# An attention and expert kernel on one core: a reordered opening, another order in the first pass, and no constant products in TensorE's tail

## The chip, the cores and the metric

One core of a Trainium2 chip runs the whole program. The metric is device time in microseconds; three runs of the kernel before gave 376.47, 375.18 and 373.44 (median 375.18). Beside them stands one profiled execution, from which all rows come.

## The reference

Four residual blocks on x (1024 rows of 128), with a context of 6404 rows of 128:

```
x = x + softmax(LN(x) @ ctx.T) @ ctx                       # exact cross attention
x = x + ffn(LN(x))                                         # relu FFN, up to 3 steps, top-512 mask
x = x + LN(linear_attention(LN(x), ctx, mask) @ dense_w + dense_b)
x = x + experts(LN(x))                                     # 16 experts, top 4, and a shared one

# linear attention, 16 heads of depth 8
qh, kh, vh = LN(q @ wq), LN(k @ wk), LN(v @ wv)            # gamma, beta
q' = relu(qh) + eps;  k' = (relu(kh) + eps) * mask
att = q' (k'.T vh) / (q' . sum k' + eps)
```

## The kernel before

Rows of x lie in columns: x, y and their kin are tiles of 128 partitions x 1024, worked in two halves of 512 (`NH` = 2), so that each half fills a bank of PSUM. The context is 50 tiles of 128 rows and a last one of 4 (`VT`, `TILES`). Each engine has its own program written out by hand, with semaphores between them; there is no planner, so what stands first in an engine's program runs first.

*Opening* (0 to 16 us). TensorE centres the two halves of x (`one(... center[:], x ...)`, L1054), ScalarE squares, TensorE forms the variance with `mean_w`, ScalarE takes logarithm and exponential for the inverse root (L561 to L566), VectorE refines it and writes y (L766 to L769). ScalarE rounds y to `y_hi` (L629); VectorE subtracts to get `y_lo`. GpSimd fills the constants. The short last tile of the context goes through the whole path ahead of the pass, difference, rounding (L591), copy (L594), projection and squares; after it come `y_hi` and the first group.

*First pass* (16 to 86 us): ten groups of five tiles, two groups to a turn of a loop. For each group ScalarE rounds the differences that TensorE made (`differ`, L1082, banks 4 and 5) to `c_hi` (L591) and copies them to `e` (L594) for GpSimd, which forms `c_lo` (L464). TensorE's eight rough products of a group (`rough`, L1102, banks 0 to 3 in pairs) wait for `c_hi`; VectorE reduces each to row maxima (L806) and merges them per group (L809). Between the rough products TensorE projects the tiles to keys and values (`project`, L1091, banks 6 and 7, a pair of tiles to a bank); ScalarE copies a pair out to z (L598), which frees the bank, and squares its four parts (L604). ScalarE's order in a turn is written as two strings: p is a pair with its copy and four squares, d a rounding with its copy.

```
for step in ("ppdp", "ppd")[u]:
```

*Second pass* (86 to 232 us): exact scores in three products per half, exponentials, weighted sums. The sum of the exponentials becomes the denominator by a product with `mean_w`. While the denominator is prepared, TensorE adds up key-value products (`add_kv`, L1195).

*Tail*. The FFN (232 to 276 us) is followed by the linear attention and its norms (276 to 323 us): products with `w_q`, with `kv_b` and `k_den` (L1054), transposes (L1302), regrouping transposes (L1312, copied out by ScalarE at L711), the dense product, variance, then centring of x and its variance again, and the gate. Between these `keep_busy(bank, n)` issues n constant products of 512 columns whose result nobody reads: 14, 8, 1, 6, 18 and 8. Then come the experts (323 to 368 us).

Of the kernel before, what the change touches and what calls it, by code (L numbers as in the profile page):

```python
# [19 lines left out]
F32 = mybir.dt.float32  # L20
# [53 lines left out]
def build(nc, t):  # L74
    ctx = ExitStack()
    with ctx:
# [58 lines left out]
        pmax = sb("pmax", [P, SLOTS, LT])  # L135
# [46 lines left out]
        diff = e[:, :, 0:GC]  # L182

# [63 lines left out]
        y_split = sem("y_split")  # L247
        diff_ready = sem("diff_ready")
# [175 lines left out]
        def _(pool):  # L424
# [4 lines left out]
            filled = ((ident, 0.0), (head_mask, 1.0), (lower, 1.0), (upper, 1.0), (mean_w, 1.0 / P), (eps5, EPS5), (eps6, EPS6),  # L429
# [31 lines left out]
            def low(u, width, col, count):  # L461
                pool.wait_ge(diff_copied, count)
                pool.sem_inc(waited, 1)
                g.tensor_tensor(c_lo[:, col], diff[:, u, 0:width], c_hi[:, col].bitcast(F32), ALU.subtract)\  # L464
                 .then_inc(diff_lo, 1)

            low(1, P, slice(VT * P, TILES * P), 2)
            with pool.Fori(0, ITERS) as i:
                for u in range(SLOTS):
                    low(u, GC, bass.ds(i * (SLOTS * GC) + u * GC, GC), i * SLOTS + u + 3)  # L470
# [51 lines left out]
        def _(act):  # L522
# [24 lines left out]
            def layer_norm(k, mid, var, eps, bias=None, sems=ln_main, link=link):  # L547
# [3 lines left out]
                def squares(j):  # L551
                    act.wait_ge(mid_s, nth + j + 1)
                    if bias is None:
                        a.activation(ln_sq[:, half(j)], ps[:, mid + j, :], ACT.Square).then_inc(sqd_s, 1)
                    else:
                        a.activation(ln_sq[:, half(j)], ps[:, mid + j, :], ACT.Square, bias=bias[:]).then_inc(sqd_s, 1)

                def root(j):
                    act.wait_ge(var_s, nth + j + 1)
                    r = ln_r[:, half(j)]  # L560
                    link(a.activation(r, ps[:, var + j, :], ACT.Ln, bias=eps[:]))  # L561
# [9 lines left out]
                for step, j in apart if k in (1, 3, 5) else together:  # L571
                    step(j)
# [10 lines left out]
            layer_norm(0, 0, 2, eps5)  # L583


            def high(u, width, dst, count):
                act.wait_ge(diff_ready, count)
                full = width == GC
                src = ps[:, 4:6, 0:HC] if full else ps[:, 4, 0:width]
                out = dst.rearrange("p (b c) -> p b c", b=2) if full else dst  # L590
                a.activation(out, src, ACT.Identity, bias=ident[:, 0:1]).then_inc(diff_hi, 1)  # L591
                act.wait_ge(diff_lo, count)
                out = diff[:, u, :].rearrange("p (b c) -> p b c", b=2) if full else diff[:, u, 0:width]
                a.activation(out, src, ACT.Identity, bias=ident[:, 0:1]).then_inc(diff_copied, 1)  # L594

            def projections(bank, tiles, n, count, freed, squared):
                act.wait_ge(kvp_ready, count)
                a.activation(z[:, tiles(0, n), 0:2 * P], ps[:, 6 + bank, 0:n * 2 * P].rearrange("p (t c) -> p t c", t=n),  # L598
                             ACT.Copy).then_inc(kvp_free[bank], 1)
                act.wait_ge(stats, squared)  # L600
# [9 lines left out]
            def body(i, last):  # L610

                q_at = 0
                for u in range(SLOTS):
                    for step in ("ppdp", "ppd")[u]:
                        if step == "d" and last and u == 1:
                            pass
                        elif step == "d":
                            high(1 - u, GC, c_hi[:, bass.ds((i * SLOTS + u + 1) * GC, GC)], i * SLOTS + u + 3)
                        else:
                            bank, nth = q_at % 2, q_at // 2  # L620
                            projections(bank, tiles_at(i * BODY + 2 * q_at), 2, i * PAIRS + q_at + 2 + KVP_CREDIT,
                                        i * (3, 2)[bank] + nth + 2 + bank, i * 4 * PAIRS + 4 * q_at + 3)
                            q_at += 1
# [111 lines left out]
        def _(dve):  # L735
# [14 lines left out]
            def layer_norm(k, mid, var, eps, out, bias=None, halves=range(NH), sems=ln_main, link=link):  # L750
# [5 lines left out]
                for j in halves:  # L756
                    r, sq, o = ln_r[:, half(j)], ln_sq[:, half(j)], out[:, half(j)]
                    dve.wait_ge(start_s, nth + j + 1)
                    if bias is not None:
                        link(v.scalar_tensor_tensor(o, ps[:, mid + j, :], bias[:], r, ALU.add, ALU.mult))  # L760
                    elif k == 3:
                        link(v.tensor_tensor(o, ps[:, mid + j, :], r, ALU.mult))
                    else:

                        scale = y_scale[:] if k == 0 else -0.5
                        link(v.scalar_tensor_tensor(o, ps[:, mid + j, :], scale, r, ALU.mult, ALU.mult))  # L766
                    dve.wait_ge(rst_s, nth + j + 1)
                    link(v.scalar_tensor_tensor(sq, ps[:, var + j, :], eps[:], sq, ALU.add, ALU.mult))
# [5 lines left out]
            link(v.memset(row_max[:], -3.0e38))  # L774
# [17 lines left out]
            layer_norm(0, 0, 2, eps5, y)  # L792
# [9 lines left out]
            def maxima(u, width, count):  # L802
# [615 lines left out]
```

## Time and profile before

| | |
|---|---|
| median of 3 runs | 375.18 us (373.44 to 376.47) |
| profiled execution, its own time | 369.76 us |
| its span, first to last instruction | 368.0 us |
| mean granted TensorE clock | 0.991 |
| busy share of the span | TensorE 93%, VectorE 75%, ScalarE 65%, GpSimd 32% |
| opening / first pass / second pass | 16 / 70 / 146 us |
| FFN / linear attention / experts | 44 / 46 / 45 us |

Busy time is the union of an engine's instructions. Matmuls overlap and their ends are modelled, so a busy TensorE need not be at its peak; the distance between the starts of successive products tells its pace. One product of fp32 operands is two records in the trace. A granted clock of 1.00 is 2.4 GHz, 0.50 is 1.2 GHz. In timeline rows the bracket gives the idle time of the engine just before, and what ended it.

### The profile page before, as it was taken

How to read it: one execution, taken by the hardware profiler on the slowest of the kernel's cores; microseconds unless marked ns; L12 is line 12 of the kernel's file. 1: busy time of each engine (PE TensorE's matmuls, PEld its weight loads, DVE VectorE, ACT ScalarE, POOL GpSimd, SP SyncE). 2: the span in 40 equal slices, each digit the busy share in tenths (PEclk: the TensorE clock that was granted, in tenths of full speed). 3: DMA queues.
4: the chain of work that ended last, by engine and by line, in shares of the span. 5: the costliest groups of instructions: out<-in, count | busy, mean ns of one | idle time of the engine just before them, and what ended most of it. 6: DMA issues, size and time to landing. Idle time of an engine off the chain costs nothing.

```text
span 368.0 us, 5397 instructions
## 1 busy us (share of the span) xinstructions
PE 340.8 (93%) x1452; PEld 246.0 (67%) x1452; DVE 274.7 (75%) x471; ACT 238.8 (65%) x575; POOL 117.7 (32%) x108
## 2 busy tenths in 40 slices
PE   5598898899999999999999999999998799799996
PEld 2376676675788888888888888644655385477663
DVE  3789899995998888888888898870497834784223
ACT  3788988988787787788788787364354345653120
POOL 5211131132473472476962562000000000004761
PEclk9789999999999999999999999999999999999999
DMA  4111211356033033134033000000000200008911
GB/s 131 36 37 37 71 36 36 92 190 215 2 108 107 0 107 108 63 107 151 19 107 106 1 14 0 2 1 0 0 2 5 64 0 3 0 7 197 236 27 57
DMA packets 10602, 22.82 MB, mean 62 GB/s; under 512 B 2084, under 2 KB 3240, under 8 KB 10584
## 3 DMA queue, kind: packets, MB, share of 16 engines
q1 hardware_dynamic: 10144, 22.44, 20.3%
q10 hardware_dynamic: 440, 0.16, 0.2%
q8 instruction: 8, 0.13, 0.2%
q14 instruction: 10, 0.08, 0.1%
HBM read 15.32 MB, written 0.59 MB: 43 GB/s over the span
## 4 chain that ended last, share of the span: by engine, by line
PE 70%; ACT 12%; DVE 11%; issue 4%; ACTq 1%; POOL 1%; DVEq 0%; POOLq 0%
PE ps L1054 10%; PE ps L1167 6%; PE ps L1161 6%; PE ps L1159 6%; PE ps L1168 6%; PE ps L1160 6%; PE ps L1169 6%; PE ps L1357 4%; ACT junk L604 4%; DVE pmax L806 3%; PE ps L1102 3%; ACT z L598 2%; PE ps L1091 2%; PE ps L1222 2%; PE ps L1338 2%
## 5 line engine op out<-in xcount | busy, mean ns | idle before, releaser
L830 DVE TENSOR_TENSOR e_lo<-ps,e_hi 128x512 fp32r<-128x512 f32 (+1 forms) x102 | 69.9, 685 | 17.9 <-ACT ps L646 17.8
L645 ACT ACTIVATE e_hi<-ps 128x512 fp32r<-128x512 f32 (+1 forms) x102 | 60.6, 594 | 28.8 <-PE ps L1161 28.2
L833 DVE TENSOR_TENSOR e_sum<-ps,e_sum 128x512 f32<-128x512 f32 (+1 forms) x102 | 69.3, 679 | 0.0
L806 DVE TENSOR_REDUCE pmax<-ps 128x1 f32<-128x640 f32 (+1 forms) x80 | 61.7, 821 | 5.8 <-PE ps L1102 5.5
L646 ACT ACTIVATE ps<-ps 128x512 f32<-128x512 f32 (+1 forms) x102 | 60.7, 595 | 0.0
L1102 PE MATMUL ps<-c_hi,y_hi 128*128 (+2 forms) x160 | 50.0, 395 | 7.7 <-ACT c_hi L591 5.6
L518 POOL TENSOR_TENSOR e<-z 128x512 f32<-128x512 f32 x15 | 19.1, 1294 | 118.3 <-DMA z<-share_rows 112.9
L1102 PEld LDWEIGHTS ps<-c_hi,y_hi 128*128 128x128 f32 x160 | 27.9, 195 | 22.0 <-issue 9.0
L1161 PE MATMUL ps<-y_hi,w_lo 128*128 128x512 f32 x102 | 40.7, 399 | 0.0
L1159 PE MATMUL ps<-y_hi,w_hi 128*128 128x512 f32 x102 | 40.4, 396 | 0.0
L1160 PE MATMUL ps<-y_lo,w_hi 128*128 128x512 f32 x102 | 40.2, 394 | 0.0
L1167 PE MATMUL ps<-e_hi,cn_hi 128*128 128x512 f32 x100 | 39.7, 397 | 0.3 <-DVE e_lo L830 0.2
L1168 PE MATMUL ps<-e_lo,cn_hi 128*128 128x512 f32 x100 | 39.7, 397 | 0.0
L1169 PE MATMUL ps<-e_hi,cn_lo 128*128 128x512 f32 x100 | 38.8, 388 | 0.0
L489 POOL TENSOR_TENSOR cn_lo<-c_in,cn_hi 128x640 fp32r<-128x640 f32 x10 | 15.8, 1576 | 61.9 <-ACT cn_hi L652 61.9
L464 POOL TENSOR_TENSOR c_lo<-e,c_hi 128x640 f32 (+1 forms) x11 | 16.0, 1450 | 58.5 <-ACT e L594 58.5
L604 ACT ACTIVATE junk<-z 128x128 f32 (+1 forms) x102 | 30.3, 298 | 3.1
L1091 PE MATMUL ps<-w_kv,c_in 128*128 128x256 f32 x102 | 31.7, 393 | 0.0
L1038 DVE TENSOR_TENSOR z<-ps,c_in 128x512 f32<-128x512 f32 x16 | 11.0, 691 | 21.5 <-PE ps L1338 17.3
L727 ACT ACTIVATE c_in<-ps 128x512 f32<-128x512 f32 x18 | 10.6, 596 | 21.7 <-PE ps L1338 21.7
L1159 PEld LDWEIGHTS ps<-y_hi,w_hi 128*128 128x128 f32 x102 | 19.1, 188 | 5.1 <-issue 0.5
L1167 PEld LDWEIGHTS ps<-e_hi,cn_hi 128*128 128x128 f32 x100 | 18.7, 187 | 5.6 <-DVE e_lo L830 1.1
(225 smaller groups left out, 629.3 us busy)
## 6 DMA issues: line engine op xcount, KB each, us to landing
z<-share_rows SPq DMA_DIRECT2D x16, 256.0 KB, 7.6
c_in<-in_ctxT SPq DMA_DIRECT2D x10, 320.0 KB, 2.9
w_hi<-c_hi SPq DMA_DIRECT2D x10, 320.0 KB, 2.5
w_lo<-c_lo SPq DMA_DIRECT2D x10, 320.0 KB, 3.1
c_in<-in_ctx SPq DMA_DIRECT2D x10, 320.0 KB, 3.5
wm<-in_wmT SPq DMA_DIRECT2D x1, 768.0 KB, 5.6
wp<-in_wpT SPq DMA_DIRECT2D x1, 768.0 KB, 6.4
e<-in_e_win SPq DMA_DIRECT2D x1, 576.0 KB, 3.9
```

The lines of the kernel that those rows point to most:

```text
L645: a.activation(e_hi[rows, buf, half(j)], bank, ACT.Exp)
L646: a.activation(bank, bank, ACT.Exp).then_inc(e_ready, 1)
L806: v.tensor_reduce(pmax[:, u, m:m + 1], ps[:, bank:bank + 2, 0:width], AX_XY, ALU.max)\
L830: v.tensor_tensor(e_lo[rows, buf, half(j)], bank, e_hi[rows, buf, half(j)].bitcast(F32), ALU.subtract).then_inc(p_ready, 1)
L833: v.tensor_tensor(e_sum[rows, half(j)], bank, e_sum[rows, half(j)], ALU.add)\
L1102: ins = mm(ps[:, bank + b, 0:width], w, c_hi[:, bass.ds(col, width)], start=True, stop=True)
L1159: mm(out, hi, y_hi[:, half(j)], start=True, stop=False)
L1160: mm(out, hi, y_lo[:, half(j)], start=False, stop=False)
L1161: mm(out, lo, y_hi[:, half(j)], start=False, stop=True).then_inc(s_ready, 1)
L1167: mm(out, hi, e_hi[rows, buf, half(j)], start=False, stop=False)
L1168: mm(out, hi, e_lo[rows, buf, half(j)], start=False, stop=False)
L1169: mm(out, lo, e_hi[rows, buf, half(j)], start=False, stop=stop).then_inc(p_free, 1)
```

## The change

- TensorE: five products of 128 columns with `mean_w` as soon as that tile is filled (GpSimd fills it first now), and 24 with `ones_r` ahead of the first pass; their result is not read. The halves of the first layer norm lie in banks 0, 1 and 2, 3 (`gap=2`), so that the first rough product needs the first half alone. The last tile's difference goes to bank 7, and the first group's difference comes ahead of the last tile's projection.
- ScalarE: the first group is rounded first, then `y_hi` by halves around its copy, then the last tile's work. In the pass, a pair's copy (p) and its squares (s) are steps of their own, and d comes ahead of a pair's squares.
- GpSimd: `y_lo` and two columns of z made from the mask, which VectorE made before.
- VectorE: maxima of all ten groups are kept apart in a larger `pmax` and merged by one reduction at the end; its loop is written out.
- The denominator's product of the first half follows that half's last weighted sums, not those of both halves.
- `keep_busy` and its 55 products are gone.
- `variance` is given its bank; apart from the first norm the banks are as before.

```diff
-            filled = ((ident, 0.0), (head_mask, 1.0), (lower, 1.0), (upper, 1.0), (mean_w, 1.0 / P), (eps5, EPS5), (eps6, EPS6),
+            filled = ((mean_w, 1.0 / P), (ident, 0.0), (head_mask, 1.0), (lower, 1.0), (upper, 1.0), (eps5, EPS5), (eps6, EPS6),
...
+            for j in range(NH):
+                pool.wait_ge(y_high, j + 1)
+                g.tensor_tensor(y_lo[:, half(j)], y[:, half(j)], y_hi[:, half(j)].bitcast(F32), ALU.subtract)\
+                 .then_inc(y_split, 1)
+            low(diff_last, slice(VT * P, TILES * P), 3)
+            g.tensor_tensor(z[:, :, 2 * P], mask[:], mask[:], ALU.mult)
+            g.tensor_copy(z[:, :, 2 * P + 1], mask[:]).then_inc(mask_set, 1)
...
+            def high_last():
+                act.wait_ge(kvp_ready, 1 + KVP_CREDIT)
+                a.activation(c_hi[:, VT * P:TILES * P], ps[:, 7, 2 * P:3 * P], ACT.Identity, bias=ident[:, 0:1])
+                a.activation(diff_last, ps[:, 7, 2 * P:3 * P], ACT.Identity, bias=ident[:, 0:1]).then_inc(diff_copied, 1)
...
-                    for step in ("ppdp", "ppd")[u]:
+                    for step in ("pspdsps", "pspds")[u]:
...
-            high(1, P, c_hi[:, VT * P:TILES * P], 1)
-            projections(1, lambda m, n: slice(VT + m, VT + m + n), 1, 1 + KVP_CREDIT, 2, 1)
-            for j in range(NH):
+            def round_y(j):
                 act.wait_ge(ln_out, j + 1)
                 a.activation(y_hi[:, half(j)], y[:, half(j)], ACT.Copy).then_inc(y_high, 1)
-            high(0, GC, c_hi[:, 0:GC], 2)
+
+            round_diff(c_hi[:, 0:GC], 2)
+            round_y(0)
+            copy_diff(0, 2)
+            round_y(1)
+            high_last()
+            projections(1, last_tile, 1, 1 + KVP_CREDIT)
+            square_sums(1, last_tile, 1, 2, 1)
...
-            for j in range(NH):
-                dve.wait_ge(y_high, j + 1)
-                v.tensor_tensor(y_lo[:, half(j)], y[:, half(j)], y_hi[:, half(j)].bitcast(F32), ALU.subtract)\
-                 .then_inc(y_split, 1)
-
-            link(v.tensor_tensor(z[:, :, 2 * P], mask[:], mask[:], ALU.mult))
-            link(v.tensor_copy(z[:, :, 2 * P + 1], mask[:]))
...
-                dve.wait_ge(pass1_free, count * LT + LT + 2)
-                v.tensor_tensor(row_max[:], row_max[:], pmax[:, u, :], ALU.max).then_inc(pmax_set, 1)
-                dve.wait_ge(pmax_set, count + 1)
...
+            for group in range(GROUPS):
+                maxima(LC if group == GROUPS - 1 else HC, group)
+            dve.wait_ge(pass1_free, GROUPS * LT + 2)
+            v.tensor_reduce(row_max[:], pmax[:].rearrange("p g m -> p m g"), AX_X, ALU.max).then_inc(pmax_set, 1)
...
+            def warm(n, tile):
+
+                for _ in range(n):
+                    one(ps[:, 6, 0:P], tile[:], tile[:])
+
+            pe.wait_ge(const0, 1)
+            warm(5, mean_w)
             pe.wait_ge(const0, N_CONST)
...
+                        if u == 0 and not last and m == 1:
+                            pe.wait_ge(ln_out, NH)
+                        elif u == 0 and not last and m == LT // NH:
+                            pe.wait_ge(y_high, NH)
...
-            differ(1, 0, P, 16, 1)
-            for j in range(NH):
-                variance(0, j, 2)
+            pe.wait_ge(c_in_s[1], 16)
+            one(ps[:, 7, 2 * P:3 * P], minus_c0[:], c_in[:, 1, 0:P], diff_ready)
+            for j in range(NH):
+                variance(0, j, 2 * j + 1)
+            for part in range(2):
+                differ(0, part, 16, 1)
             pe.wait_ge(centred, 4)
             project(1, 0, 1, 0, 1, True)
-            for part in range(2):
-                differ(0, part, HC, 16, 2)
-            pe.wait_ge(y_high, NH)
+            pe.wait_ge(consts, 6)
+            warm(24, ones_r)
+            pe.wait_ge(y_high, 1)
...
-            weigh(cnl_hi[:], cnl_lo[:], slice(0, VR), 0, 2 * VT, True)
-            for j in range(NH):
+            for j in range(NH):
+                weigh_half(j, cnl_hi[:], cnl_lo[:], slice(0, VR), 0, 2 * VT, True)
                 pe.wait_ge(e_free, 2 * TILES + 3 + j)
                 one(ps[:, 6 + j, :], mean_w[:], e_sum[:, half(j)], den_ready)
...
-            keep_busy(0, 14)
...
-                    keep_busy(2, 8)
...
-                    keep_busy(3, 1)
...
-            keep_busy(3, 6)
...
-            keep_busy(2, 18)
...
-                    keep_busy(5, 8)
```

## Rows read from the trace of the kernel before

**Rows 1.** Windows view; columns: stretch, length, busy time by engine, clock, DMA.

```profile
9.80:13.10 3.30, 0.03 (x1) 0.00 (x0) 3.04 (x5) 3.21 (x8) 0.00 (x0) 1.00 0.36 99
16.00:20.60 4.60, 4.57 (x13) 4.04 (x14) 2.76 (x5) 1.63 (x6) 1.54 (x1) 0.50 0.00 0
275.50:277.50 2.00, 0.00 (x0) 0.00 (x0) 1.93 (x6) 0.00 (x0) 0.00 (x0) 1.00 0.00 0
```

**Rows 2.** Timeline of the opening; columns: start, length, engine, line, operation.

```profile
3.99 3.46 PE L1054 MATMUL ps<-x,center 128*128 128x512 f32 x4 [3.99 <-POOL minus_c L442]
...
7.51 1.89 PE L1054 MATMUL ps<-z,mean_w 128*128 128x512 f32 x4
...
11.53 0.69 DVE L769 SCALAR_TENSOR_TENSOR y<-z,y 128x512 f32<-128x512 f32 x1
...
12.39 0.35 ACT L591 ACTIVATE c_hi<-ps,ident 128x128 fp32r<-128x128 f32 x1
...
13.70 0.69 DVE L769 SCALAR_TENSOR_TENSOR y<-z,y 128x512 f32<-128x512 f32 x1
...
13.97 1.13 ACT L629 ACTIVATE y_hi<-y 128x512 fp32r<-128x512 f32 x2
...
16.03 0.90 PE L1102 MATMUL ps<-c_hi,y_hi 128*128 x2 [1.10 <-ACT c_hi L591]
```

**Rows 3.** The chain that ended last, two pieces early in the first pass.

```profile
16.92 0.85 PE ps L1091 x2
...
23.36 0.43 PE ps L1091 x2
```

**Rows 4.** Timeline of one turn of the first pass, and its end.

```profile
59.04 0.58 PE L1102 MATMUL ps<-c_hi,y_hi 128*128 x2 [1.23 <-ACT c_hi L591]
...
59.65 6.17 DVE L806 TENSOR_REDUCE pmax<-ps 128x1 f32<-128x640 f32 x8 [0.70 <-PE ps L1102]
...
60.91 0.60 ACT L598 ACTIVATE z<-ps 128x512 f32 x1 [1.44 <-PE ps L1091]
...
63.23 0.70 PE L1082 MATMUL ps<-c_in,minus_c 128*128 128x320 f32 x2
...
64.71 0.77 ACT L591 ACTIVATE c_hi<-ps,ident 128x640 f32 x1
...
65.72 0.56 PE L1102 MATMUL ps<-c_hi,y_hi 128*128 x2 [0.34 <-ACT c_hi L591]
...
66.07 0.58 ACT L598 ACTIVATE z<-ps 128x512 f32 x1
...
72.57 0.56 PE L1102 MATMUL ps<-c_hi,y_hi 128*128 128x320 f32 x2 [1.03 <-ACT c_hi L591]
...
79.57 6.02 DVE L806 TENSOR_REDUCE pmax<-ps 128x1 f32<-128x644 f32 x8
```

**Rows 5.** TensorE's timeline behind the second pass.

```profile
234.14 3.51 PE L1195 MATMUL ps<-z 128*128 128x130 f32 x30
```

**Rows 6.** Timeline of the linear attention and its norms.

```profile
282.99 3.85 PE L1054 MATMUL ps<-cn_hi,ones_r 128*128 128x512 f32 x14
...
287.03 1.10 PE L1054 MATMUL ps<-e_sum,kv_b 128*128 128x512 f32 x2 [0.20 <-DVE k_den L975]
...
294.96 1.07 DVE L995 SCALAR_TENSOR_TENSOR y<-ps,e 128x512 f32<-128x512 f32 x1
...
296.62 1.91 PE L1302 MATMUL ps<-ident,y 128*32 128x128 f32 x16
...
302.86 0.60 ACT L711 ACTIVATE z<-ps 128x512 f32<-128x512 f32 x1 [1.71 <-PE ps L1312]
...
304.26 1.88 PE L1054 MATMUL ps<-z,w_dense 128*128 128x512 f32 x4
...
307.47 4.77 PE L1054 MATMUL ps<-cn_hi,ones_r 128*128 128x512 f32 x18
...
312.08 1.02 PE L1054 MATMUL ps<-x,center 128*128 128x512 f32 x2
```

More of the change, by code:

```diff
@@ L570, in layer_norm @@
                 apart = (squares, 0), (root, 0), (squares, 1), (root_square, 0), (root, 1), (root_square, 1)
-                for step, j in apart if k in (1, 3, 5) else together:
-                    step(j)
+                for action, j in apart if k in (1, 3, 5) else together:
+                    action(j)
             act.add_instruction(mybir.InstLoadActFuncSet(name=nc.get_next_instruction_name(), act_func_set_id=LN_EXP_SET,
@@ L748, in _, with layer_norm @@
             link = chain_on(dvc)
-            def layer_norm(k, mid, var, eps, out, bias=None, halves=range(NH), sems=ln_main, link=link):
+            def layer_norm(k, mid, var, eps, out, bias=None, halves=range(NH), sems=ln_main, link=link, gap=1):
                 ln_sq, ln_r = ln_scratch(k)
@@ L1060, in centre, with variance @@
                 one(ps[:, mid + j, :], center[:], x[:, half(j)], ln_mid)
-            def variance(k, j, var, sems=ln_main):
+            def variance(k, j, bank, sems=ln_main):
                 nth = NH * k if sems is ln_main else 0
                 pe.wait_ge(sems[1], nth + j + 1)
-                one(ps[:, var + j, :], mean_w[:], ln_scratch(k)[0][:, half(j)], sems[2])
+                one(ps[:, bank, :], mean_w[:], ln_scratch(k)[0][:, half(j)], sems[2])
             pe.sem_inc(kvp_ready, KVP_CREDIT)
@@ L1073, in _, with differ @@
                 pe.wait_ge(x_in[j], 16)
-                one(ps[:, j, :], center[:], x[:, half(j)], ln_mid)
-            def differ(u, part, width, loaded, count):
+                one(ps[:, 2 * j, :], center[:], x[:, half(j)], ln_mid)
+            def differ(u, part, loaded, count):
                 if part == 0:
@@ L1081, in differ @@
                     pe.wait_ge(diff_copied, count)
-                ins = mm(ps[:, 4 + part, 0:width], minus_c0[:], c_in[:, u, part * HC:part * HC + width],
-                         start=True, stop=True)
-                if part == 1 or width == P:
+                ins = mm(ps[:, 4 + part, 0:HC], minus_c0[:], c_in[:, u, part * HC:part * HC + HC], start=True, stop=True)
+                if part == 1:
                     ins.then_inc(diff_ready, 1)
@@ L1117, in body @@
                         if step == "d" and not (last and u == 1):
-                            differ(1 - u, part, HC, i * 16 + 32, i * SLOTS + u + 3)
+                            differ(1 - u, part, i * 16 + 32, i * SLOTS + u + 3)
                             part += 1
@@ L1161, in scores, with weigh_half @@
                     mm(out, lo, y_hi[:, half(j)], start=False, stop=True).then_inc(s_ready, 1)
+            def weigh_half(j, hi, lo, rows, buf, unit, stop):
+                pe.wait_ge(p_ready, unit + j + 1)
+                out = ps[:, 4 + j, :]
+                mm(out, hi, e_hi[rows, buf, half(j)], start=False, stop=False)
+                mm(out, hi, e_lo[rows, buf, half(j)], start=False, stop=False)
+                mm(out, lo, e_hi[rows, buf, half(j)], start=False, stop=stop).then_inc(p_free, 1)
             def weigh(hi, lo, rows, buf, unit, stop):
                 for j in range(NH):
-                    pe.wait_ge(p_ready, unit + j + 1)
-                    out = ps[:, 4 + j, :]
-                    mm(out, hi, e_hi[rows, buf, half(j)], start=False, stop=False)
-                    mm(out, hi, e_lo[rows, buf, half(j)], start=False, stop=False)
-                    mm(out, lo, e_hi[rows, buf, half(j)], start=False, stop=stop).then_inc(p_free, 1)
-            pe.wait_ge(y_split, NH)
+                    weigh_half(j, hi, lo, rows, buf, unit, stop)
             pe.wait_ge(wt_in[0], 32)
@@ L1203, in _ @@
                 add_kv(1 + j)
-                variance(1, j, 6)
+                variance(1, j, 6 + j)
             add_kv(3)
@@ L1249, in _ @@
             for j in range(NH):
-                variance(2, j, 0)
+                variance(2, j, j)
             pe.wait_ge(tied, 1)
@@ L1272, in _ @@
                 for j in range(NH):
-                    variance(2, j, 0, again)
+                    variance(2, j, j, again)
                 pe.wait_ge(again[4], NH)
-            def keep_busy(bank, n):
-                for _ in range(n):
-                    one(ps[:, bank, :], ones_r[:], cn_hi[:, 0, 0:HALF])
             for j in range(NH):
@@ L1285, in _ @@
                 add_kv(8 + j)
-                variance(3, j, 6)
-            keep_busy(0, 14)
+                variance(3, j, 6 + j)
             for j in range(NH):
```

95 lines of the change are left out of this document (50 added, 45 removed).

## The prediction

> **What bounds the kernel now.** I read the busy time by stage first, in the table above and in the stretches of the windows view, then the timeline of the opening and of one turn of the first pass, then the chain of waits, then TensorE's rows in the tail. No engine bounds the whole. In the second pass (86 to 232 us) TensorE streams without a break, and the change leaves that pass alone, so nothing is won or lost there. The three places that it edits are each bound by something else.
>
> In the opening everything waits for the first layer norm. The first rough product starts at 16.03 [rows 2], although the first half of y is ready at 12.22 (11.53 + 0.69): ScalarE first rounds, copies and squares the last tile, rounds both halves of y, and only then rounds the first group. TensorE's clock also matters here. Between 9.8 and 13.1 TensorE does nothing; the granted clock, 1.00 there, is 0.50 from 16.0 to 20.6 [rows 1], that is 1.2 instead of 2.4 GHz. Two records of a projection take 0.85 us at that level and 0.43 us after it [rows 3]. The very first products are slow too: four records of 512 columns in 3.46 us against four in 1.89 [rows 2], so the durations show the lower level where the clock column has no entry yet.
>
> In the first pass VectorE's 16 reductions of a turn (two groups) are 16 x 0.771 = 12.34 us (eight in 6.17), and ScalarE's work is 5 pairs at 1.90 (two of them from 60.91 to 64.71) and 2 roundings with their copies at 1.36 (64.71 to 66.07): 12.2 us. The turn takes 13.53 (59.04 to 72.57) [rows 4]. Neither floor is met, because each group starts with a wait in a ring: PE waits 1.23 for c_hi, then ScalarE waits 1.44 for the first projection pair, and VectorE 0.70 for the first product. The rounding of the next c_hi stands behind the squares of the pair before it; this is what ends last.
>
> In the tail, short steps pass from engine to engine. TensorE looks busy there only because of the 55 constant products.
>
> **The change, part by part.** *Opening, up to the first rough product.* The five small products with mean_w start when GpSimd's first fill is done, ahead of the centring product at 3.99, which waits for x; the forecast takes them to be over by then. If they bring the higher level forward, the second half's two centring records take 0.43 each instead of 0.86, and variance and everything after it come 0.75 earlier, the rest going to x's arrival (bounds: 0 if the level rises no sooner, 1.7 if all four records are at the higher level) [rows 2]. ScalarE is then through with the norm at 12.39 - 0.75 = 11.64, rounds the first group (0.68), then the first half of y (0.57, half of 1.13), and TensorE may start 0.2 later: 13.1 instead of 16.03. Before that it has the 24 products with ones_r. They are in no row; the nearest are 30 products of 130 columns in 3.51 [rows 5], 0.117 each, so 2.8 us. They follow the norm's products, through at 9.8 - 0.75, and the four difference records that now come first (two in 0.70, overlapping [rows 4], some 1.1 for four): 10.2 to 13.0, just hidden. If each cost as much as a product of 512 columns (4.77/18 = 0.27 [rows 6]), they would end at 16.7 and the whole of the 2.9 be gone; the row with nearly their width decides. What they buy is that TensorE has no stretch like 9.8 to 13.1, so I take the higher level from here on.
>
> *First group.* Rough product 1 waits for both halves of y (14.39 - 0.75 = 13.64), the reductions start at 13.1 + 0.61 = 13.7. ScalarE now does the copy, the other half of y and the last tile's work inside this group, until about 15.9 (12.9 + 0.7 for the copy; y's half, ready at 13.64, to 14.2; three short copies at 0.35 and two squares at 0.3); its first pair and half a pair more (1.90 + 0.6), then the next rounding at 18.4 and, 1.01 later (64.71 to 65.72), group 1's first product at 19.4 [rows 4]. VectorE is busy with group 0 till 13.7 + 6.17 = 19.9, so this backlog costs next to nothing. The two y_lo subtractions and the two small mask columns leave VectorE for GpSimd, which idles here; the last tile's c_lo behind them is due only when the next copy wants its slot at about 19. Nothing waits for y_lo before the second pass. The added waits in TensorE's loop (for ln_out, for y_high) are met from the second turn on.
>
> *Turns after that.* With t = 0 at the first product: pair 0 is copied at 1.87 as now, its squares, then pair 1's copy from 3.77 to 4.37. The rounding may follow at once but needs the difference products, issued at 63.23 (4.19) and through at 4.8. It starts at 4.8 instead of 5.67, so VectorE runs on without a hole into the second half. ScalarE: copy and pair 1's squares (1.3) to 7.46, pairs 2 and 3 to 11.26, pair 4's copy to 11.86, the second rounding, and the next turn's first product 1.01 later at 12.87, say 12.8; the floor is 12.34, the old turn 13.53 [rows 4]. The left-over squares fall into the 1.44 that ScalarE waited before. The merge of the maxima of each group goes too, but VectorE's waits stood behind c_hi, so it counts for nothing by itself; one reduction over 80 values at the end takes its place.
>
> *Sum of the pass.* From the rounding at 18.4 ScalarE needs 1.36, squares 1.3, two pairs 3.8 and a copy 0.6 to the next rounding, and 1.01 more to group 2's first product: 26.5. Three turns: 64.9. The last turn has no second rounding and runs at VectorE's pace: 64.9 + 0.6 + 6.17 + 6.02 = 77.7, against 79.57 + 6.02 = 85.59 now [rows 4]: **-7.9**. Bounds: at the reductions' floor 13.7 + 80 x 0.771 = 75.4, -10.2; with the old turns and only the start gained, 7.9 - 4 x 0.7, -5.1.
>
> *After the second pass.* The denominator's first product moves between the halves of the last tile. But TensorE then has 30 products from 234.14 to 237.65 [rows 5] that end just as the next step needs it, so an earlier denominator meets a busy engine: 0, at best -1.
>
> *Tail.* Most constant products end before their successor's operand is there. Two lots don't: eight run on past the operand of the second transposes (VectorE done 296.03, transposes 296.62: 0.5), six past that of the dense product (ScalarE done 303.46, product 304.26: 0.7), and the single one between two batches is itself 0.25 [rows 6]. Together **-1.4**. The price is the clock. With the fillers gone, TensorE has no work from 282.99 + 0.3 (the modelled end of the variance) to 287.03, and from 307.8 to 312.08: 3.7 and some 4 us, both longer than the 3.3 us of 9.8 to 13.1 after which the clock came down. Against that stands a pause of 2.0 us, from 275.5 to 277.5, through which the clock stayed at 1.00 [rows 1]. Both new pauses are longer than either, so I let the clock fall in each. Then the four records with kv_b and k_den that ScalarE waits for take 0.86 each, +1.7, and after the second pause the second half's centring and variance, again four records, +1.7; by then TensorE has done enough slow work that the level returns, as it did at 20.6 [rows 1, 3]. Together **+3.4** (bounds 0 and 14.5, below).
>
> The Trainium skill has a rule against this part: "TensorE: Matmul & The Clock Gate", section "Why this matters for your kernels", says to avoid idle gaps between bursts of matmuls, as the clock then goes back to its half level. By that rule the clock falls at both pauses, and the sum is the one above. The trace agrees: 1.00 up to 13.1, 0.50 from 16.0 [rows 1].
>
> **The rivals.** *The clock holds in the tail.* The 2.0 us pause speaks for it, the 3.3 us one against. It gives -7.9 - 1.4 = -9.3, 365.9; with one fall of the two, 367.6.
>
> *The pass keeps its old pace*, because ScalarE's new order only moves its wait, or the clock falls in the opening all the same and group 0's steps take 1.39 instead of 0.77 for a good part of 7 us. Either takes about 2.9 of the 7.9 back: -7.9 + 2.9 - 1.4 + 3.4 = -3.0, 372.2. For it: TensorE idles anyway till the first operand, and the ring's links remain; against: both floors are 1.2 below the old turn.
>
> *Slower: TensorE stays at the lower level through the tail.* Place: from 287 to the expert products at 322.6. Its work there that others wait for is four transposing batches at 1.9 [rows 6] and some sixteen records of 0.43 (the kv, dense, variance and centring products): 7.6 + 6.9 = 14.5, and that much is added. -7.9 - 1.4 + 14.5 = +5.2, 380.4. It decides from the point where the work between two waits is too thin, even when doubled, to bring the level back; more than 9.3 us so lost makes the kernel slower. For it: half of that stage would be waiting; against: each slow product also fills its pause.
>
> **How the numbers follow.** The profiled execution took 369.76 us (span 368.0), the median of the three runs is 375.18; the sum consists of differences in device time, which I carry to the median as they stand: 375.18 - 7.9 - 1.4 + 3.4 = **369.3**. Chances: forecast 0.42; clock holds, wholly or once, 0.26; old pace or cold opening 0.19; slower 0.08; nothing of note changes 0.05. About 1% (3.8 us) is what a measurement can tell from no change. The forecast and the first rival lie beyond it except for the forecast's upper edge: faster 0.66; same 0.25 (that edge, the old pace, no change); slower 0.09. The range goes from a pass near its floor with a clock that holds once, 364, to the old pace with some more lost in the tail, 375.
>
> **What would show it.** In the profile after: the first rough product near 13.1 and none of the first group's reductions apart by more than 0.8; the granted clock 1.00 from the opening through the pass; turns of about 12.8; the last reduction ending near 77.7; c_hi rounded ahead of the squares, and PE's wait for it gone. In the tail, pauses of 3.7 and 4 us, a granted clock of 0.50 behind each, and records of 0.86 there. Wrong would be: a rough product that waits for the 24 products, turns of 13.5, a clock of 1.00 through the tail, or 0.50 up to the experts.

## The result, and the profile after

The changed kernel takes 375.00 us at the median of 21 runs (372.59 to 375.83); the kernel before, run beside it, 376.27 (369.93 to 377.30). The ratio is 1.0062 with an interval of 1.0032 to 1.0092: no change that matters, where 369.3 was forecast. The kernel before spreads with its mean granted clock (0.991 in its shortest runs, 0.967 to 0.973 in its longest), and as the comparisons leave out runs over 1.5% above a kernel's shortest, a ratio sets a kernel against the runs of before below some 375.4 us; medians over all runs stand beside it here.

The profiled execution of after took 374.07 us (span 372.3, mean clock 0.944), 4.3 more than that of before. First the timeline of its opening (start, length, engine, line, operation), against [rows 2]:

```profile
4.05 3.26 PE L1073 MATMUL ps<-x,center 128*128 128x512 f32 x4 [0.17 <-POOL minus_c L444]
...
7.37 1.89 PE L1073 MATMUL ps<-z,mean_w 128*128 128x512 f32 x4
...
10.41 2.98 PE L1073 MATMUL ps<-ones_r 128*128 128x128 f32 x24
...
12.26 0.78 ACT L596 ACTIVATE c_hi<-ps,ident 128x640 fp32r<-128x640 f32 x1
...
14.01 0.55 PE L1127 MATMUL ps<-c_hi,y_hi 128*128 x2 [0.62 <-ACT y_hi L653]
```

The order is the one forecast, and the first rough product comes 2.0 us sooner, at 14.01 instead of 16.03, not the forecast 2.9. The variance product moved by only 0.14 (7.37 for 7.51), where the products with `mean_w` were given 0.75. Behind it VectorE's timeline of the first pass, against [rows 4]:

```profile
27.46 12.63 DVE L828 TENSOR_REDUCE pmax<-ps 128x1 f32<-128x640 f32 x16 [0.27 <-PE ps L1127]
40.33 8.48 DVE L828 TENSOR_REDUCE pmax<-ps 128x1 f32<-128x640 f32 x11 [0.24 <-PE ps L1127]
...
53.17 24.98 DVE L828 TENSOR_REDUCE pmax<-ps 128x1 f32<-128x640 f32 x32 [0.26 <-PE ps L1127]
78.19 0.30 DVE L834 TENSOR_REDUCE row_max<-pmax 128x8 f32<-128x80 f32 x1
```

A turn is 12.87 (40.33 - 27.46) and 12.84 us, sixteen reductions almost without a hole, and the last reduction ends at 78.15 (53.17 + 24.98) instead of 85.59: 7.4 of the forecast 7.9. The lead is 7.7 us where the FFN's product with `wc2` starts (253.63 for 261.36). Then it melts. The windows view (stretch, length, busy time with counts of PE, PEld, DVE, ACT and POOL, granted clock, DMA), cut where the clock changes, shows where:

```profile
252.00:256.00 4.00, 3.96 (x20) 2.28 (x18) 1.69 (x5) 1.13 (x4) 0.00 (x0) 0.98 0.02 4
256.00:266.00 10.00, 10.00 (x29) 5.61 (x28) 7.08 (x19) 2.24 (x5) 0.00 (x0) 0.50 0.00 0
266.00:283.00 17.00, 11.21 (x53) 7.52 (x51) 11.37 (x24) 8.45 (x14) 0.00 (x0) 1.00 0.01 3
283.00:290.00 7.00, 5.72 (x7) 2.47 (x8) 4.58 (x10) 1.32 (x2) 0.00 (x0) 0.51 0.27 84
290.00:300.20 10.20, 7.79 (x65) 6.36 (x63) 5.81 (x9) 5.33 (x7) 0.00 (x0) 1.00 0.00 0
300.30:307.00 6.70, 5.92 (x12) 2.62 (x12) 0.00 (x0) 1.97 (x3) 0.00 (x0) 0.50 0.01 2
307.10:310.40 3.30, 0.88 (x2) 0.05 (x1) 1.77 (x3) 3.17 (x6) 0.00 (x0) 1.00 0.00 0
310.50:317.30 6.80, 4.95 (x6) 1.68 (x6) 3.93 (x6) 1.84 (x4) 0.00 (x0) 0.50 0.00 0
317.30:320.70 3.40, 1.74 (x5) 0.40 (x3) 2.14 (x3) 2.67 (x5) 0.00 (x0) 1.00 0.00 0
320.80:330.90 10.10, 9.19 (x30) 7.83 (x31) 8.46 (x38) 4.75 (x8) 0.00 (x0) 0.50 0.00 0
```

In before's profile the same work, from 232 to 323 us, ran at 1.00 throughout:

```profile
232.00:276.00 44.00, 42.60 (x171) 23.61 (x169) 26.80 (x48) 20.15 (x35) 0.00 (x0) 1.00 0.00 1
```

So there are four stretches at 1.2 GHz behind 283 instead of the two forecast, and one at 256 in the FFN, which the change does not touch. And one loss has nothing to do with the clock: TensorE's branch over the skipped FFN steps. First VectorE's verdict and TensorE's next product in the timeline of after, then the branch itself, from the view of its line (durations in ns, start in us), of after and of before:

```profile
270.66 0.15 DVE L953 TENSOR_SCALAR go_on<-fresh 128x1 int32<-128x1 f32 x1
...
274.82 1.12 PE L1073 MATMUL ps<-y,w_q 128*128 128x512 f32 x2 [3.60 <-issue]
```

```profile
L1294 PEldq COMPARE_BRANCH  x1: 3366/3366/3366, 271.4 to 271.4; - x1
```

```profile
L1259 PEldq COMPARE_BRANCH  x1: 433/433/433, 277.1 to 277.1; - x1
```

The 3.60 us of idle "issue" ahead of `w_q` are this branch. Both traces have, near it, a read of 16 KB by q8, one of the two DMA queues that carry instructions: in before at 272.48, 4.6 us ahead of the branch, in after at 272.33, inside it. The DMA view of after, from 271.4 to 274.8 (packets, MB, share):

```profile
q8 instruction: 1, 0.02, 1.6%
```

The running difference of the two profiles, after minus before: -7.4 at the end of the first pass, -7.7 at the FFN's product, -5.7 at the verdict (270.66 for 276.33; the stretch at 256 cost 2.1), -2.7 at `w_q` (the branch, 2.9), -2.7 at `kv_b` (284.28 for 287.03), -0.4 at the centring (311.66 for 312.08), +1.7 at the second gate batch (323.32 for 321.66), +4.3 at the end.

### The profile page after: what moved, and what is told of

Read it like the earlier page. It is cut to its first block, busy times and chain, and to the rows that moved or that the text cites. A ratio compares the mean times of both kernels' runs of the same rounds, so it can differ in the third digit from the quotient of the medians.

```text
span 372.3 us, 5263 instructions
## 1 busy us (share of the span) xinstructions
PE 345.4 (93%) x1431; PEld 248.3 (67%) x1431; DVE 272.0 (73%) x457; ACT 238.3 (64%) x575; POOL 121.1 (33%) x112
## 4 chain that ended last, share of the span: by engine, by line
PE 76%; ACT 11%; DVE 8%; issue 3%; POOL 1%; ACTq 0%; DVEq 0%; POOLq 0%
PE ps L1073 10%; PE ps L1199 6%; PE ps L1200 6%; PE ps L1194 6%; PE ps L1192 6%; PE ps L1193 6%; PE ps L1201 6%; PE ps L1380 4%; PE ps L1127 4%; PE ps L1116 4%; ACT junk L623 3%; PE ps L1359 3%; PE ps L1360 2%; PE ps L1361 2%; PE ps L1230 2%
## 5 line engine op out<-in xcount | busy, mean ns | idle before, releaser
L1127 PE MATMUL ps<-c_hi,y_hi 128*128 (+2 forms) x160 | 48.9, 387 | 3.8 <-ACT c_hi L596 2.2
L1116 PE MATMUL ps<-w_kv,c_in 128*128 128x256 f32 x102 | 30.8, 383 | 0.0
L1057 DVE TENSOR_TENSOR z<-ps,c_in 128x512 f32<-128x512 f32 x16 | 11.0, 691 | 23.3 <-PE ps L1361 15.8
```

Of the source, the lines that this page charges most:

```text
L1127: ins = mm(ps[:, bank + b, 0:width], w, c_hi[:, bass.ds(col, width)], start=True, stop=True)
```

## The experiments

Theories, as they are named below. A: the forecast's, that the opening gives some 7 us and the lack of the constant products brings the clock down in the tail and takes most of it back. C: the FFN's product with `wc2`, which has 32 rows only, lets the clock fall whatever the change does. J: the opening's additional products lengthen TensorE's program ahead of the branch, so that the branch's target is not at hand when the branch is taken.

**e0: the kernel before again.** No edit.

> The kernel before once more, for the granted clock of every run. If its times (369.9 to 377.3) are a matter of TensorE's clock, runs near 370 have a mean granted clock near 0.99 and runs near 376 one of some 0.96 to 0.97, with a stretch at 0.50 in the FFN, where the changed kernel has one too (255.9 to 266.1). If the spread comes from elsewhere (transfers, ScalarE), the clock is near 0.99 in all of them.

376.46 us (373.50 to 377.30, 4 runs), clocks 0.968 to 0.982; ratio 1.0108 (0.9983 to 1.0233) for one and the same program, which shows how far such a ratio can be trusted here. Its profile (374.7 us of span, clock 0.972) was at 0.50 from 15.8 to 22.6, 234.3 to 237.7, 305.9 to 309.4 and 326.4 to 333.2. So the spread of before is its clock; but the falls lay in the key-value products and the tail, not in the FFN. The profile on which the forecast rests had one such stretch, in the opening [rows 1].

**e1: the opening alone.** The changed kernel with the constant products of before put back.

```
+            keep_busy(0, 14)      # behind w_q; then 8, 1, 6, 18 and 8 as before
```

> The changed kernel with the 55 constant products put back where they were. Theory A (the falls of the clock behind 283 come from the missing fillers): 1.00 from 283 on, the linear attention takes its old time, and 5 to 7 us come back from the 375.0: 368 to 370, mean clock about 0.97, with the fall in the FFN (256 to 266) still there. Rival B (the tail's clock falls because the whole program now lies earlier, fillers or not): stretches of 0.50 behind 283 remain and the time is 373 to 376.

370.32 us (368.74 to 372.95 in all runs but one of 1908); ratio 0.9973 (0.9923 to 1.0022), by medians 5.7 below before (376.03). The time is 0.3 above A's range and far from B's; but A's "no fall behind 283" was wrong: the clock was at 0.50 at 257 and 271, and then, as B expects, from 298 to 305 and at 322. Against after the products are worth 4.7 us. The branch took 3506 ns here too.

**e2: the tail alone.** The kernel before without the 55 products.

```
-            keep_busy(0, 14)      # and the five other calls
```

> The kernel before without its 55 constant products, opening and first pass as before. Theory A: several stretches at 0.50 between 283 and 331 and 5 to 7 us more than the kernel before, 376 to 382. Rival B: the clock holds as in the profile of before, and the tail gains the 1.4 us of operands that were waited past: 1 us faster to equal.

379.43 us (379.11 to 380.73); ratio 1.0215 (1.0140 to 1.0291), by medians 3.4 above before. Behind the FFN the clock fell at 281, 291, 304 and, for long, at 315 (ahead of it at 14 and 233, near where it did in e0):

```profile
314.60:335.00 20.40, 15.54 (x34) 8.81 (x35) 13.26 (x42) 9.27 (x15) 0.00 (x0) 0.50 0.00 1
```

This is A: taken alone, the edit of the tail makes the kernel slower.

**e3: 128 rows in the FFN's product.** The changed kernel; `wc2` and `r1_b` get 96 rows of zeros more.

```
-        wc2 = sb("wc2", [CK, FULL])
+        wc2 = sb("wc2", [P, FULL])
```

> The changed kernel, but the six records that multiply r1_b by wc2 (32 rows of the array) get 128 rows, the other 96 of zeros: same columns, same time, same result. Theory C (the clock falls at 255.9 because these products fill a quarter of the array's rows): 1.00 through the FFN, w_q products some 4 to 5 us earlier (274.8 to about 270), total 370 to 371. Rival D (rows don't matter, only when the engine is busy): the fall at 256 stays and the time is that of the changed kernel, 374 to 375.5.

372.40 us (371.63 to 376.12), 2.6 under after and 1.4 over C's range: `w_q` started at 272.38 and not near 270, as the branch took 3786 ns. The fall at 256 is gone:

```profile
232.00:272.00 40.00, 34.09 (x127) 18.09 (x125) 23.28 (x47) 17.20 (x30) 0.00 (x0) 1.00 0.01 1
```

Another came at 272, where TensorE stands in the branch. Over all the profiles of this study, the five kernels with 128 rows had no fall from 252 us up to the branch; of the nine with 32 rows four had one (after, e1, e4, e9). That speaks for C, as something that 32 rows allow and do not force. But C's "whatever the change does" is not borne out: the four with a fall all have ScalarE's new order in the first pass, and the five without have the old one (before, e0, e2, e5, e7). So the change may have brought this fall by when it lets the product start; no run separates the two.

**e4: e1 without the 24 products.**

```
-            warm(24, ones_r)
```

> This is the new opening with the constant products of the tail back in (the kernel of e1), less the 24 products by ones_r ahead of pass 1. Two things are asked. (1) The jump over the skipped feed-forward steps. Theory J: the 24 products put 48 instructions more ahead of the branch in TensorE's program, so that the block that holds the branch's target is no longer fetched ahead of the verdict; without them, from the end of VectorE's verdict to the first w_q product is 1.1 us again (4.15 in e1), and the time falls by 3 us from that. Rival J': the wait is of the branch itself or of what w_q reads, and stays at 4 us. (2) The opening. If the 24 products carry the granted clock over the wait for y_hi, the level falls in pass 1 without them for some 7 us, which costs up to 3 us; if they don't, the first rough product comes at 13.1 to 13.5 us instead of 14.0 and pass 1 ends 0.5 us earlier. Theory J with the clock lost: 369 to 371; J with the clock kept: 366 to 367.5; J' with the clock lost: 372 to 374.

371.55 us (367.81 to 372.11); ratio 0.9981 (0.9929 to 1.0032). The branch is short again:

```profile
L1293 PEldq COMPARE_BRANCH  x1: 344/344/344, 273.8 to 273.8; - x1
```

But the clock is at 0.50 from 13.2 to 20.0, behind 3.35 us in which TensorE waited for `y_hi`, and the first reductions stand apart:

```profile
14.84 0.82 DVE L828 TENSOR_REDUCE pmax<-ps 128x1 f32<-128x640 f32 x1 [0.79 <-PE ps L1127]
16.23 0.82 DVE L828 TENSOR_REDUCE pmax<-ps 128x1 f32<-128x640 f32 x1 [0.56 <-PE ps L1127]
```

The last reduction ends at 80.96 (78.15 in after and 77.10 in e1, whose opening is the same). The 24 products do carry the clock over the wait, for 2.8 to 3.9 us, and the long branch takes a part of that back: by medians e4 is 1.2 above e1, and 0.5 above J's range for a lost clock. A short branch was not all, though. Two key-value products behind `w_q` TensorE stood still once more:

```profile
277.58 1.46 PE L1229 MATMUL ps<-z 128*128 128x130 f32 x6 [2.00 <-issue]
```

**e5: the kernel before with 24 products more.**

```
+            pe.wait_ge(consts, 6)
+            for _ in range(24):
+                one(ps[:, 6, 0:P], ones_r[:], ones_r[:])
             pe.wait_ge(y_high, NH)
```

> The kernel before with 24 more products by ones_r just ahead of the wait for y_hi, where TensorE waits anyway: nothing else is changed. Theory J (the program's length ahead of the branch decides whether the jump's target is at hand): from the verdict to w_q takes 4 us instead of 1.08, and the time is 3 us over that of before in runs of one granted clock, unless the products also save a fall of the clock in the opening (e0 had one at 15.8 to 22.6 us), which gives up to 2 us back; so 376 to 380 at the median. Rival J' (something else of the new opening, such as the moved halves of y or VectorE's order, delays w_q): 1.1 us from verdict to w_q, and 374 to 376.5.

379.33 us (375.55 to 382.76, 4 runs); ratio 1.0152 (1.0029 to 1.0274). The long branch came with the products, in a kernel that has nothing else of the change:

```profile
L1262 PEldq COMPARE_BRANCH  x1: 3821/3821/3821, 280.7 to 280.7; - x1
```

J', that something else of the opening delays `w_q`, falls. The profile was also at the lower level from 14.2 to 24.4 and the 24 products, started late, took 5.68 us there, so the time itself tells little.

**e6: several at once.** e1 with 128 rows, without the 5 products, and with 10 plain fp32 products of 512 columns for the 24.

```
-            warm(24, ones_r)
+            for _ in range(10):
+                one(ps[:, 6, :], center[:], x[:, half(0)])
```

> The new opening with the constant products of the tail, the 128 rows of the feed-forward product (e3), no 5 products by mean_w, and in place of the 24 products by ones_r 10 of 512 columns (center by x), about as long in time less 0.8 us but 20 instructions in place of 48. Theory J: the jump is at 1.1 us again; with the 128 rows the fall at 257 is gone too. From e1 (370.3): less 3 us for the jump and its idle time, less 1.5 to 3 for the falls at 257 and 271, so 364.5 to 367. If J fails: 368 to 369.

376.25 us (375.59 to 376.62): a miss by my own sizing. A plain fp32 product of 512 columns is two records of 0.43 us:

```profile
10.61 8.75 PE L1076 MATMUL ps<-x,center 128*128 128x512 f32 x20
```

So the first rough product came at 18.79. J's short branch did not come either (3606 ns), although there were fewer products: the program was not yet short enough, as e8 and e9 show.

**e7: ScalarE's old order.** e1 with d behind the squares.

```
-                    for step in ("pspdsps", "pspds")[u]:
+                    for step in ("pspsdps", "pspsd")[u]:
```

> The kernel of e1 with ScalarE's order within a turn of pass 1 as before: both projections with their square sums ahead of the rounding of the difference. My forecast's term: turns of 13.53 us instead of 12.85 at three pairs and so, over the four full turns, the last of VectorE's reductions ends 2.5 to 3.5 us later (81 us instead of 78.2); the time 372.5 to 374. Rival: the turn's 0.7 us come from VectorE, which no longer merges a maximum per group (0.3 us), and from GpSimd taking over y_lo, and the order is worth nothing: 370 to 371 with the last reduction at 78.2.

374.83 us (370.78 to 376.13), 4.5 over e1 by medians (ratio 1.0042, 0.9973 to 1.0111). VectorE's timeline of the pass:

```profile
29.10 6.17 DVE L828 TENSOR_REDUCE pmax<-ps 128x1 f32<-128x640 f32 x8 [0.89 <-PE ps L1127]
...
42.83 6.18 DVE L828 TENSOR_REDUCE pmax<-ps 128x1 f32<-128x640 f32 x8 [0.88 <-PE ps L1127]
...
70.05 12.33 DVE L828 TENSOR_REDUCE pmax<-ps 128x1 f32<-128x640 f32 x16 [0.68 <-PE ps L1127]
```

A turn is 13.73 (42.83 - 29.10) with a hole of 0.5 to 0.9 ahead of each group, although the merges and `y_lo` are off VectorE; reductions from first to last take 67.6 us (14.74 to 82.38), in e1 63.6 (13.55 to 77.10). The order alone is worth 4.1 us, the rival nothing.

**e8: e1 with 128 rows and a short warm-up.** Three plain products for the 24, three for the five.

```
-            warm(5, mean_w)
+            warm(3, mean_w)
...
-            warm(24, ones_r)
+            for _ in range(3):
+                one(ps[:, 6, :], center[:], x[:, half(0)])
```

> The new opening with the tail's constant products, the feed-forward product of 128 rows, and a shorter warm-up ahead of pass 1: 3 plain products of 512 columns (center by x, 0.87 us each at the upper level by e6) in place of the 24 by ones_r, and 3 in place of 5 by mean_w. TensorE's program is then 21 weight loads shorter ahead of the branch than the changed kernel's (2 more than e4's, whose branch took 0.34 us; e5 and e6, 9 more than e4, took 3.6 to 3.8). Theory J: the branch takes 0.3 to 0.5 us, and from e1 (370.3) the jump gives 3 us and the falls at 257 and 271 about 2: 364.5 to 366.5. Rival: the branch is short but the time comes back in front of kv_b, because VectorE's work and not TensorE's sets that stage: 367 to 369.

369.51 us (367.41 to 371.12); ratio 0.9938 (0.9891 to 0.9986). The branch took 344 ns, but the time missed J's forecast by 3 and came out near the rival's. In the opening the level rose only at 10.26 (6.68 in after), and the first rough product came at 15.55. And behind the branch the time did come back ahead of `kv_b`, but not by VectorE's work: one key-value product behind `w_q` TensorE stood still again.

```profile
274.33 1.89 PE L1234 MATMUL ps<-z 128*128 128x130 f32 x7 [2.15 <-issue]
```

**e9: the short warm-up in the changed kernel.** The same lines, nothing else.

> The changed kernel itself (no constant products in the tail, the 32-row product as it is) with only the shorter warm-up of e8. Theory J: the branch takes 0.3 to 0.5 us instead of 3.37 and w_q starts 2 to 3 us earlier; the time is 372 to 373.5 instead of 375.0, the clock's falls being as many as before. Rival (what is won at the branch is lost to one more fall of the clock, or w_q waits for y anyway): 374.5 to 376.

372.72 us (370.72 to 374.38), 2.3 under after by medians; ratio 1.0035 (0.9988 to 1.0083). The branch took 344 ns and `w_q` started at 271.87 instead of 274.82, as J has it. But here too TensorE stood still one key-value product later, so that `kv_b` started only 0.9 us sooner than in after (283.40 for 284.28):

```profile
274.97 1.05 PE L1231 MATMUL ps<-z 128*128 128x130 f32 x7 [1.87 <-issue]
```

The other 1.5 us of the profile's 2.4 came behind that, where from 283 on the clock was at 0.50 for 23.9 us in sum instead of 30.7.

**e10: e8 without the products by `mean_w`.**

```
-            pe.wait_ge(const0, 1)
-            warm(3, mean_w)
```

> The kernel of e8 without the products by mean_w that run ahead of the first product of the opening. My forecast gave them 0.75 us at the centring product by the upper level; the changed kernel's trace showed 0.8 us there or less, and e1's, whose level rose 2 us sooner, 1.0. If they are worth nothing: the time of e8 within 0.5 us. If they bring the level up sooner: 0.7 to 1.5 us slower than e8.

366.23 us (365.79 to 367.78, 4 runs); ratio 0.9880 (0.9772 to 0.9988). Both expectations missed: it is 3.3 faster than e8. The level rose at 7.08 without any such product. In the seven profiles with them it rose between 4.67 (e1) and 10.26 us (e8), median 6.68; in the seven without between 6.79 and 8.98, median 7.32. So they do not set it; a gain of some 0.6 us is not excluded. 1.4 of the 3.3 are in the opening (first rough product 14.16 for 15.55), the rest behind the branch: e10 does not stand still behind `w_q` as e8 did for 2.15 us, and was at 0.50 from 269.9 to 273.3, e8 from 273.1 to 279.9.

**e11: only two lots of constant products.** e10 with the 14 and the 18 alone.

```
-                    keep_busy(2, 8)
...
-                    keep_busy(3, 1)
...
-            keep_busy(3, 6)
...
-                    keep_busy(5, 8)
```

> The kernel of e10 with only those of the tail's constant products that stand in the two pauses which my forecast named for the falls of the clock: 14 ahead of kv_b and 18 ahead of the centring. The 23 others (8, 1, 6 and 8, of which my sum said that operands wait behind them for 0.5 + 0.7 + 0.25 us) are left out. My forecast's reading, that the two pauses alone bring the falls and the rest only delays: 364.8 to 366.2, none or as many falls behind 283 as in e10. Rival, that the falls hang on the whole tail's thin stretches, as in the changed kernel (four falls, two of them outside of those pauses): one or two falls more than in e10, 367.5 to 370.

366.19 us (365.10 to 367.62 in all runs but one of 855); ratio 0.9816 (0.9753 to 0.9879): the time of e10. The timelines of e10 and of e11, from `kv_b` to the dense product, each with the window of its last stretch at the lower level behind it:

```profile
280.69 1.10 PE L1076 MATMUL ps<-e_sum,kv_b 128*128 128x512 f32 x2 [0.18 <-DVE k_den L997]
...
298.50 2.94 PE L1076 MATMUL ps<-z,w_dense 128*128 128x512 f32 x4
```

```profile
317.00:321.10 4.10, 4.10 (x15) 3.52 (x16) 3.52 (x16) 2.74 (x4) 0.00 (x0) 0.59 0.00 0
```

```profile
281.34 1.10 PE L1076 MATMUL ps<-e_sum,kv_b 128*128 128x512 f32 x2 [0.21 <-DVE k_den L997]
...
296.88 2.78 PE L1076 MATMUL ps<-z,w_dense 128*128 128x512 f32 x4 [0.78 <-ACT z L742]
```

```profile
315.00:321.70 6.70, 5.84 (x18) 4.97 (x19) 5.46 (x32) 2.79 (x4) 0.00 (x0) 0.50 0.00 0
```

This stage takes 15.54 us in e11 and 17.81 in e10, but e10 spent its last 1.3 us at the lower level. In before, whose stage ran at 1.00 throughout as e11's did, it is 17.23 (287.03 to 304.26): operands did wait behind the 15 products, for 1.7 us. About half of what e11 wins on e10 goes again at the gate, where the lower level lasts twice as long: from the second gate batch to the transposes of `comb` it is 7.90 us for 6.74. The number of falls is that of e10.

## Why the prediction was wrong

*First pass: right.* -7.9 forecast, -7.4 in the profiles. The turn came out at 12.85 (12.8 forecast), and e7 shows that ScalarE's order is the cause. The start was 0.9 late: the 0.75 given to the products with `mean_w` did not come (0.14 at the variance, and e10 loses nothing without them). What the forecast took from them, an earlier level, is what counts: in the nine profiles of the new opening (all but e6) the first rough product comes in the order in which the level rose, from 12.96 for 4.67 us (e1) to 15.55 for 10.26 (e8). The 24 products were sized well (2.98 us for 2.8) and do hold the clock (e4).

*A step that failed, as a term put at nothing: the branch, +2.9 in the profiles.* The sum had no step between the second pass and `kv_b` but the denominator, which cost and gave nothing, as forecast. Every added product was costed as time on TensorE, none as length of its program. From VectorE's verdict to `kv_b` it is 10.70 us in before and 13.62 in after, both at 1.00. Ahead of the branch TensorE's queue has this many records in the traces (weight loads, register and control instructions, without the products), and the branch took:

| kernel | records ahead | branch, ns |
|---|---|---|
| before, e0, e2 | 1391 | 433, 437, 437 |
| e10, e11 | 1401 | 337 |
| e4 | 1406 | 344 |
| e8, e9 | 1407 | 344 |
| e5, e6 | 1415 | 3821, 3606 |
| after, e1, e3, e7 | 1429 | 3366, 3506, 3786, 3786 |

The length decides, whatever the products are. And it is one place in the program that does: the products behind `w_q` that had to wait in e4, e8, e9 (shown there) and, for 0.49 us, in e11 all stand behind 1412 records, though the branches ahead of them stand behind 1406, 1407, 1407 and 1401.

```profile
273.21 0.58 PE L1232 MATMUL ps<-z 128*128 128x130 f32 x1 [0.49 <-issue]
```

In all fourteen profiles q8 reads 16 KB from 0.9 to 1.4 us after the branch begins: within the branch in the six kernels where it is long, behind it in the eight where it is short. Where TensorE waited, at the branch or later, its next product starts 2.4 to 3.0 us after the start of that read. So a branch whose target lies behind that place takes the wait itself; with a target just ahead of it the branch is short and the wait follows some products later; in before (1391) TensorE comes there after the read is through and does not wait at all. That the block holds the instructions behind that place is what lengths, waits and reads say together; the trace does not name what was read. By times the term has no clean price: e9, 2.3 under after, waits as well, only later. The Trainium skill, "Advanced Engine Details and Errata", section "ISA Cache", states cache lines of 16 KB, which it gives as 256 instructions. The trace agrees as far as the 16 KB of each read go; no run shows the 256. The Trainium skill's section "Control Flow Timing" on that page puts a compare-and-branch at about 108 ns; TensorE's measured 337 to 437 at best, and the measurement decides.

*The step that failed by its size: the clock in the tail.* I let the clock fall at the two pauses and took 1.7 us for each, +3.4, less 1.4 that operands had waited: +2.0. The constant products are worth 4.7 (e1 against after) or 3.4 (e2 against before); between the two profiles after loses 7.0 behind `kv_b` (-2.7 there, +4.3 at the end). Both pauses are in the profile after (3.47 us of idle time ahead of `kv_b`, 3.68 ahead of the centring) and the clock fell around them. But four stretches at 0.50 came instead of two, and the last lasts into the expert products. My third rival, the lower level through the whole tail, had the right place and was too dear (+14.5): the level came back in between each time. The direct gain was sized well: from `kv_b` to the dense product 1.7 (e11 against before) for 1.4.

*The base.* The sum was made against an execution with a clock of 0.991 and its differences carried to a median at which the clock is some 0.972. There before itself loses more at the lower level: e0, against the forecast's profile, 1.4 us by the end of the first pass, 1.3 up to the FFN and 3.9 behind `kv_b`. That fits a tail that costs 7.0 between the profiles and only 3.4 to 4.7 in the times. By medians the opening gives 5.7 with the long branch (e1). That this and the tail's 4.7 make -1.0, where -1.3 was measured, is no test, as both are taken against e1; with the tail's 3.4 from e2 it is -2.3.

*What the pauses do not explain* are the stretches at 256, 300 and 321 in after. The rule of the Trainium skill which the forecast cites (idle gaps bring the clock down) is borne out at 283 and at 310. At 256 TensorE had been busy for 3.96 of the 4.00 us before (the first of the windows above), so there the measurement decides: the clock fell without a pause, for 2.1 us that no term of the sum stood for. It did so at 300 too, behind regrouping transposes of 32 columns, while at 321 TensorE had been busy for 1.74 of 3.40 us:

```profile
296.90:300.20 3.30, 3.30 (x33) 3.29 (x31) 1.40 (x3) 1.39 (x3) 0.00 (x0) 1.00 0.00 0
```

e3 makes the 32-row product the likely cause at 256. Why one execution falls there and another doesn't stays open, as does what sets the level's rise in the opening (4.7 to 10.3 us).

The version that beats both is the new opening with three plain products for the 29, 128 rows in the FFN's product and constant products in the tail: 366.2 us (e10, e11), by medians some 9 under after and 8 to 10 under the runs of before beside it (373.94 for e11, 376.38 for e10).

## What to carry to other kernels

Judge products that keep an engine's clock up by the whole stage behind them, and take them out alone before taking them out with anything else: here a good reordering (7.4 us) paid for their removal. Count what an edit adds to an engine's program ahead of a taken branch, and look at the branch's own duration in the trace, and at idle "issue" time among the products behind it: there the same wait can come back. Before differences of one profiled execution are carried to a median, look whether its granted clock is that of the median run.

## What the runs showed of the hardware

- A taken branch of TensorE cost 337 to 437 ns or 3366 to 3821 ns, by the length of its program ahead of the branch; 8 records more were enough (1407 to 1415).
- Behind a short branch TensorE could still wait, for 0.49 to 2.15 us, always at the same place of its program (behind 1412 records), 2.4 to 2.7 us from the start of a read of 16 KB by q8.
- The granted clock fell with TensorE busy, behind products of 32 rows (3.96 of 4.00 us busy, then 0.50 from 256 to 266), in four of nine profiles; with 128 rows it did not in any of five.
- Five or three small products at the start did not set when the higher level came (4.67 to 10.26 us in seven profiles with them, 6.79 to 8.98 in seven without).
